# Gated cross-attention and three leaf trees on one core: transpose mode for the sorted rows, first tree's turns one pair earlier, results copied three pairs behind

## The edit

Three edits, all in the leaf stage.

1. VectorE copies the result of pair i-3 instead of pair i-2 after it has made the inputs of pair i (`Y_LAG`). The two banks `ps_a` and `ps_d` and the ring of four in `YS` stay.
2. The turn is done by four transposes (`nc.tensor.transpose`) instead of four matmuls. Source, identity and target are the same.
3. In the first tree, load u is turned at step u-1 instead of u; loads 0 and 1 both at step 0. So one step may now have two turns, and the table `turns` holds lists. The steps at which SP issues loads follow from the same table.

```
+Y_LAG = 3
...
-            return n if s == 0 else PAIRS * (s - 1) + LOADS + 5 + n
-
-        turns = {turned_at(u): u for u in range(SETS * LOADS)}
+            return max(0, n - 1) if s == 0 else PAIRS * (s - 1) + LOADS + 5 + n
+
+        turns = {}
+        for u in range(SETS * LOADS):
+            turns.setdefault(turned_at(u), []).append(u)
...
             for i in range(NP + 1):
-                if i in turns:
-                    u = turns[i]
+                for u in turns.get(i, []):
...
             for i in range(NP + 2):
-                if i in turns:
-                    u = turns[i]
+                for u in turns.get(i, []):
...
-                            last = nc.tensor.matmul(ps_exp[:, u % 2, D * (1 - k) + P * a:D * (1 - k) + P * (a + 1)],
-                                                    GX[:, u % GXR, k, a:D:2], ident[:, :], start=True, stop=True,
-                                                    skip_group_check=True)
+                            last = nc.tensor.transpose(ps_exp[:, u % 2, D * (1 - k) + P * a:D * (1 - k) + P * (a + 1)],
+                                                       GX[:, u % GXR, k, a:D:2], ident[:, :])
...
-            for i in range(NP + 2):
+            for i in range(NP + Y_LAG):
...
-                r = i - 2
+                r = i - Y_LAG
```

## The computation

```
xn = layernorm(x)
q, k, v = xn @ Wq.T + bq, ctx @ Wk.T + bk, ctx @ Wv.T + bv     # 16 heads of 16
x = x + tanh(g_xattn) * (causal_softmax(q k.T / 4) v @ Wo.T + bo)

xf = layernorm(x), as 2048 rows
def tree(xf):                       # three of them: q, k and v
    cur = 0
    repeat 4 times:                 # a path down a binary tree of 15 nodes
        cur = 2 * cur + 1 + (xf . node_w[cur] + node_b[cur] >= 0)
    leaf = cur - 15                 # one of 16 leaves, for each row
    return relu(xf @ w1[leaf] + b1[leaf]) @ w2[leaf] + b2[leaf]     # 256 -> 64 -> 256
x = x + tanh(g_ffn) * softmax(tree_q @ tree_k.T / 16) @ tree_v      # over each sequence's tokens
```

## Baseline

| | |
|---|---|
| median of three runs | 562.97 us (562.13 to 563.65) |
| the profiled execution | 561.54 us, of them 559.4 us in the span from its first to its last instruction |
| TensorE (matmuls) busy | 453.9 us, 81% |
| VectorE busy | 345.1 us, 62% |
| ScalarE busy | 202.9 us, 36% |
| GpSimd busy | 139.6 us, 25% |
| mean granted TensorE clock | 0.93 of full |

### Its profile

How to read it: one execution, slowest core, us unless ns; L and a number is a source line. 1 busy time by engine, 2 the same in 40 slices (tenths; PEclk the granted TensorE clock), 3 DMA queues, 4 the chain that set the end, 5 groups by cost and what they waited for, 6 DMA issues and landing times.

```text
span 559.4 us, 9566 instructions
## 1 busy us (share of the span) xinstructions
PE 453.9 (81%) x2907; PEld 277.9 (50%) x2907; DVE 345.1 (62%) x1093; ACT 202.9 (36%) x420; POOL 139.6 (25%) x165
## 2 busy tenths in 40 slices
PE   3658859979889698889988872049898898989998
PEld 2243334434554245535454451038686685657766
DVE  4836487788667885597748567305656656644442
ACT  3200214446344253355635600004444353343332
POOL 8400330050002500000000002756255444575000
PEclk9877797999999798999989996569999999999999
DMA  8662195032900219000700198556785875644001
GB/s 251 167 192 62 39 226 114 3 115 83 183 1 29 86 41 188 1 3 2 222 5 4 34 179 167 192 181 198 236 264 181 232 230 180 202 129 121 32 28 57
DMA packets 60744, 68.00 MB, mean 122 GB/s; under 512 B 6039, under 2 KB 56020, under 8 KB 60692
## 3 DMA queue, kind: packets, MB, share of 16 engines
q1 hardware_dynamic: 54615, 54.24, 35.9%
q0 software_dynamic: 5152, 12.95, 7.6%
q10 hardware_dynamic: 928, 0.20, 0.2%
HBM read 40.20 MB, written 26.87 MB: 120 GB/s over the span
## 4 chain that ended last, share of the span: by engine, by line
PE 59%; DVE 22%; issue 6%; DMA 5%; POOL 3%; DVEq 1%; ACT 1%; ACTq 1%; SPq 0%; POOLq 0%
PE ps_exp L822 5%; PE ps_pv L839 5%; PE ps_max L800 5%; PE ps_max L1031 4%; PE ps_exp L1013 4%; DVE ps_max L1201 4%; PE ps_a L1044 3%; PE ps_max L1060 3%; PE ps_d L1044 3%; POOL xs_dram L538 3%; PE ps_d L760 3%; PE ps_a L1082 3%; PE ps_d L1082 2%; DMA QK<-MT 2%; PE ps_d L735 2%
## 5 line engine op out<-in xcount | busy, mean ns | idle before, releaser
L650 ACT ACTIVATE PT<-ps_exp 128x512 f32<-128x512 f32 (+1 forms) x176 | 94.3, 558 | 134.3 <-PE ps_exp L827 133.3
L1201 DVE CUSTOM_DVE_ANT_0 ps_max<-ps_max,maskw 128x384 f32<-128x384 f32 (+1 forms) x128 | 79.6, 635 | 41.0 <-PE ps_max L800 39.1
L538 POOL DMA_INDIRECT xs_dram<-XS,POSI x48 | 46.7, 974 | 190.2 <-DVE POSI L1431 155.6
L800 PE MATMUL ps_max<-QK 96*128 96x128 bf16 (+3 forms) x256 | 67.3, 316 | 19.3 <-DVE MX L1201 13.7
L822 PE MATMUL ps_exp<-QK 99*128 99x512 bf16 (+3 forms) x256 | 66.1, 312 | 3.6 <-DMA QK<-MT 3.6
L706 ACT ACTIVATE PT<-ps_max,B1T 64x128 f32<-64x128 f32 x93 | 33.7, 363 | 48.3 <-PE ps_max L1031 41.1
L1013 PE MATMUL ps_exp<-ident,Q 128*128 128x128 f32 x192 | 27.4, 288 | 28.5 <-DMA Q<-xs_dram 28.5
L839 PE MATMUL ps_pv<-PT,VA 128*32 128x128 f32 (+3 forms) x512 | 49.2, 460 | 0.0
L1204 DVE TENSOR_REDUCE MX<-ps_max 128x2 f32<-128x512 f32 (+1 forms) x48 | 32.5, 688 | 21.2 <-PE ps_max L804 21.1
L822 PEld LDWEIGHTS ps_exp<-QK 99*128 99x128 bf16 x256 | 24.1, 101 | 41.8 <-ACT PT L650 15.9
L800 PEld LDWEIGHTS ps_max<-QK 96*128 96x128 bf16 x256 | 22.2, 101 | 44.4 <-DVE MX L1201 22.1
(11 more groups left out here) (194 smaller groups left out, 804.2 us busy)
## 6 DMA issues: line engine op xcount, KB each, us to landing
ys_dram<-PARTS SPq DMA_DIRECT2D x45, 256.0 KB, 3.0
QK<-parts_dram SPq DMA_DIRECT2D x36, 256.0 KB, 7.1
parts_dram<-PARTS SPq DMA_DIRECT2D x16, 384.0 KB, 2.6
Q<-xs_dram SPq DMA_DIRECT2D x24, 256.0 KB, 3.5
QK<-parts_dram SPq DMA_DIRECT2D x24, 128.0 KB, 2.7
X<-in_x_dram SPq DMA_DIRECT2D x4, 512.0 KB, 9.3
out_dram<-X SPq DMA_DIRECT2D x16, 128.0 KB, 1.7
XS<-in_ctx_dram SPq DMA_DIRECT2D x3, 512.0 KB, 6.5
```

The costliest lines, as they stand in the source:

```text
L538: nc.gpsimd.indirect_dma_start(out=xs_dram[s][:, :], out_offset=bass.IndirectOffsetOnAxis(ap=POSI[:, c:c + 1], axis=0), in_=XS[:, t, :], i ...
L650: nc.scalar.activation(PT[:, grp % 2, heads[0]:heads[-1] + 1, START[j]:START[j] + w], ps_exp[:, k % EXP_BANKS, 0:w * len(heads)].rearrange ...
L800: last = nc.tensor.matmul(ps[:, a, :], q_of(b, HG * hg + h, ROWS, P * i, P * (i + 1)), k_of(b, HG * hg + h, ROWS, 0, w), start=(a == 0), s ...
L1201: nc.vector.tensor_tensor_reduce(scores, scores, maskw[:, S - w:S], 1.0, LOWEST, ALU.add, ALU.max, MX[:, b % 2, hg, i, heads[0]:heads[0] + ...
```

## Expected

TensorE was taken to bound leaf-stage steps with a turn, register reads those without (floor near 2.1 us). Savings of 2.9 + 3.2 + 2.8 = 8.9 us from 562.97 gave 554.0 us; range 549.5 to 560.5.

## Measured

The kernel now needs 1.0% less time.

The changed kernel takes 557.2 us at the median of twenty runs, the kernel before 562.3 in the same comparison. Two of the twenty, of 562.0 and 752.4 us, count as slow and are left out of the ratio; the other 18 lie between 553.6 and 561.3, with their median at 556.8. The ratio is 0.9897 [0.9875, 0.9919], or 5.8 us less. The kernel is faster, and the time lies in the range (549.5 to 560.5), but 8.9 us were predicted.

What follows compares the result with a forecast made beforehand.

Steps and rivals of the forecast that it cites:

- A turn gives back 0.48 us: TensorE's turn of sorted rows: four transposes replace four f32 products taking 1.10 us, saving 0.48 us, bounded 0 to 0.50.
- Rival 4: TensorE's turns: transposes no cheaper with a stride of two, only about 1 us gained, 562 us; chance 0.04.
- A turned pair takes 2.20 us: Leaf-stage step with a turn: falls to 2.20 us, between 2.10 and 2.45, saving 3.2 and 2.8 us in trees two and three.
- Rival 1: Leaf stage: register reads are a harder floor, 2.45 us a turned pair; 4.0 us gained, 559 us; chance 0.12.
- The first tree gives 2.9 us: First tree: pair 0 0.5 us earlier, pair 1's step 0.4 us shorter, the next five steps 2.0 us shorter.
- The 0.4 us for pair 1: First tree: pair 1's step still has a turn and keeps most of its saving, another 0.4 us.
- Rival 3: Start of leaf stage: clock rises later with transposes, up to 3.5 us lost on 16 warming matmuls, 557.5 us; chance 0.06.
- The lag is worth 0, unturned pairs stay: VectorE's copies three pairs behind: taken as 0, at most 4.8 us gain; steps without a turn stay near 2.1 us.
- The shift on TensorE that was priced at up to 0.9 us: Layer two waits for the later copy once, then TensorE runs behind VectorE: 0, at worst 0.9 us.
- rival 5: Layer two waits for VectorE's late copy in all 24 unturned pairs: 7.4 us slower, 570 us; chance 0.06.
- Rival 2: Leaf stage: looser coupling pays too, turned pairs 2.10, unturned 1.99 us; 14.6 us gained, 548 us; chance 0.10.
- Loads, stores and attention cost 0: SP's later loads and stores are covered, taken as 0, at most 4 us; attention starts earlier and stays as long.

Runs made afterwards that it cites:

- lag_only: The kernel before with only VectorE's copies moved to three pairs behind, turns still products; ratio 1.001 [0.998, 1.004] to the kernel before.
- transpose_only: The kernel before with only the turns' products made transposes, no lag of three, no turn ahead; ratio 0.988 [0.984, 0.992] to the kernel before.
- no_lag: The whole change with results copied two pairs behind instead of three; ratio 0.987 [0.983, 0.990] to the kernel before.
- start_products: The whole change with turns 0 to 2 as products again; ratio 0.991 [0.989, 0.994] to the kernel before.
- no_bounds: The whole change without run-time bounds tests on leaf-number reads on three engines; ratio 0.970 [0.967, 0.974] to the kernel before.
- before_no_bounds: The kernel before without run-time bounds tests on leaf-number reads on three engines; ratio 0.984 [0.980, 0.988] to the kernel before.
- transpose_no_bounds: Transposes alone (lag of two, no turn ahead) without run-time bounds tests on three engines; 546.3 us, ratio 0.971 [0.967, 0.975] to the kernel before.

## Review

### Why the prediction was right in kind and too large

**A turn gives back 0.48 us: right.** 1.10 became 0.63, so 0.47. That is 0.03 us more than the transposes of the earlier trace rows take; that the stride of two is the reason was not tried. Rival 4 is out.

**A turned pair takes 2.20 us: this term was mis-sized.** It takes 2.28 as the mean over trees two and three (2.31 over the four kernels with transposes and all reads in place). The forecast for the two trees was 3.2 + 2.8 us; 2.7 + 2.1 came, and by the four kernels' means (18.5 and 18.5) against those of before and lag_only (20.5 and 20.3) only 2.0 + 1.9. TensorE's own 2.10 was right (2.11 measured, in a pair of two slots), and so was the floor at its mean. The step that failed is "since two bounds of equal size, both uneven, add a little". A step ends when the later of the two is done, and the reads are uneven from step to step. The 16 turned steps together exceed 16 x 2.11 by 2.7 us; four of them, those of 2.36 to 3.20 us, hold 2.4 of it, and in all four TensorE's own reads ended last.

Removals agree, but none takes all of the excess away: turned pairs fall to 2.16 and 2.20 without the tests, to 2.25 without TensorE's reads, and to 2.23 without TensorE's and VectorE's, where ScalarE's reads were left. In the kernel before, removing the tests took them only from 2.57 to 2.53, which is what the products alone need (seven pairs at 2.58 and one of a single slot at 2.15).

Could the size have been had from the profile of before? One can take the larger of 2.11 and each of the 13 unturned steps of pairs 6 to 11 and 19 to 27, and then the mean. That gives 2.16 us from the kernel before, which is no better than the 2.20 that was taken. From the whole change it gives 2.27 (2.28 measured), but from transpose_only, no_lag and start_products 2.14, 2.31 and 2.26, where 2.29, 2.34 and 2.33 were measured. So it came out low in all four, by 0.01 to 0.15 us, and one profile does not tell how far above it the reads will fall: the mean of these 13 steps ran from 2.08 to 2.24 us over the six kernels with all reads and tests in place.

**Rival 1 was half right.** Its mechanism is what ate the missing part, its price (2.45) was too high. The argument against it, that in the earlier trace rows the reads were ready in time, held for most steps of a TensorE that needed 2.58 us, though even there three of the 16 turned pairs began 0.21 us after TensorE's own test; it says nothing about 2.10.

**The first tree gives 2.9 us: too much.** In the profile of the whole change it gave nothing: from the first load to pair 11 it took 34.74 us, the kernel before 34.55. transpose_only took 32.68: 1.9 us, without any turn ahead. The 0.4 us for pair 1 came (1.73 to 1.26 between the first two layer ones), in transpose_only too. The four turned steps, forecast at 2.20 us, took 2.3 at the mean in the whole change, held by TensorE's reads. The turn ahead added nothing that can be told. Without the tests both orders reach pair 11 in 29.3 and 29.5 us. The step "eight transposes in two turns take about as long as these eight products, so the warming matmuls start where they did" overlooked that the alternative, one turn of four transposes, starts them sooner: with an early rise of the clock, pair 0 comes 8.8 to 8.9 us after the first load's issue without the turn ahead and 9.3 to 9.5 with it. Turn 1 also waited 0.38 us for its load, which the prediction had in time. And the unturned pairs 6 to 11 took 1.1 us more in this profile (10.06 before, 11.14 after), in steps of up to 2.5 us; lag_only and no_lag show the same (11.4), transpose_only does not (10.2).

**Rival 3 was right in what it looked at and wrong in its cause.** In the profile of the whole change the clock did rise 3.5 us later than before, and that cost about 1.5 us (with the turn ahead, load to pair 0 takes 10.9 to 11.1 us with a late rise and 9.3 to 9.5 with an early one). But lag_only and start_products rose late with products around the start, and of the nine kernels with transposes there six rose early (2.8 to 3.1 us after the first turn) and three late (5.9 to 6.4). The rise thus differs between executions of like kernels; what decides it was not found, and one profile of each kernel can't tell it. The Trainium skill ("TensorE: Matmul & The Clock Gate", Part 4: PE-mode transpose) says that a transpose does not count as busy in the same way for the clock gate. By that the rise would come later behind a turn made of transposes; here it came 2.9 us after the first turn in transpose_only and in the kernel before alike. That is a weak test, since only 0.73 us of transposes stand ahead of the warming matmuls in transpose_only; the stronger rows against it are those of transposes alone.

**The lag is worth 0, unturned pairs stay: right.** 1.001 for the lag alone; unturned pairs 2.13 before and 2.18 after. The shift on TensorE that was priced at up to 0.9 us doesn't show, nor does rival 5's wait in the rows above. Rival 2 is out, since TensorE's own reads bound the unturned pairs as well.

**Loads, stores and attention cost 0: right.** The attention moved by 0.04 us, and in the whole change VectorE does not wait for stores.

**The sum.** The leaf stage of the profiled execution got 4.3 us shorter, with some 1.5 lost to the late clock; over the timed runs it was 5.8 us, and there the mean granted clock varies from run to run for both kernels. Against 8.9, the profile lacks 1.3 us in the two later trees, 3.1 in the first, and 0.3 in unturned pairs. With the means of the four kernels for the later trees and transpose_only for the first, about 2.1 and 1.0 us are missing, which fits the 5.8.

### What to carry to other kernels

When an edit brings the bounding engine down to the level of a second, uneven bound, don't take the larger of the two means. Take the larger of the two step by step, from stretches of the trace in which the second bound stands alone, and then the mean; and expect somewhat more than that, since here it came out 0.01 to 0.15 us a step too low in four kernels. To see which bound ends last in a step, look at the end of the engine's own register work, not only at the releaser that the profile names. When an engine's instruction stream is the second bound, list every instruction in it: the test of bounds behind each register read was worth more here than the edit on the matmuls (9 us on the kernel before, 11 on the changed one, against 6.8). Taking out the second bound alone is a cheap check: where the stretch in question doesn't move, as the turned pairs of the kernel before, the first bound is real there.

### What the runs showed of the hardware

- A bounds test is 0.151 + 0.018 us on TensorE's stream and 0.190 + 0.023 us on VectorE's. Removing it on three engines took an unturned pair from 2.13 to 1.69 us (13.52/8) in the kernel before.
- Reads into registers are uneven. TensorE's took at least 0.29 us in every kernel; their mean was 0.403 us before, 0.412 in the whole change, and 0.386 to 0.447 over the six kernels with all reads and tests in place. The longest mean, 0.504, is that of no_bounds, but before_no_bounds has 0.407, so that reads become longer when other work goes is not shown.
- Long reads of several engines can end together: in the whole change one of ScalarE (1.105 us), one of TensorE (0.930) and one of VectorE (0.904) all ended between 448.76 and 448.78 us. What they waited for was not tried.
- With transposes and without the tests, pairs come so fast that VectorE's copies of results begin to wait for stores; no kernel with tests and reads shows that. Two groups of VectorE's copies in no_bounds (busy us, mean ns, then the idle time before them by what ended it):

```profile
L1492 DVE COPY PARTS<-ps_a 128x512 f32<-128x512 f32 x23 | 15.9, 691 | 11.1 <-PE ps_a L1044 4.9 <-issue 3.5 <-DMA ys_dram<-PARTS 2.4
L1492 DVE COPY PARTS<-ps_d 128x512 f32<-128x512 f32 (+1 forms) x22 | 14.7, 667 | 10.8 <-PE ps_d L1044 4.5 <-issue 3.5 <-DMA ys_dram<-PARTS 2.4
```

2.4 + 2.4 us of idle time are left by the ring of four; with the lag of two (transpose_no_bounds) it was 3.4. Most of it stands at the start of the second tree, whose turned pairs (18.32) stay above the third's (16.90); whether the waits are the reason is not shown, and a longer ring was not tried.
